# Self-loop scores merged on VectorE instead of written by eleven DMAs, and six edge batches moved from the output product to the counting stage

### Which function is being tuned?

```python
src = concat([edge_index[0], loop]); dst = concat([edge_index[1], loop])
msg = xl[src] + xr[dst]                         # 4 heads of 64
e = einsum('ehd,hd->eh', leaky_relu(msg, 0.2), att)
m = segment_max(e, dst)
p = exp(e - m[dst])
alpha = p / (segment_sum(p, dst) + 1e-16)
out = segment_sum(alpha[..., None] * xl[src], dst)
return out.reshape(n, 256) @ W_up
```

### What does the change do?

The eleven diagonal DMAs are gone. The table keeps -1e30 there unless the edge list has the cell, and `gat_phase` takes, for each tile and head, the larger of the table's cell and the loop score on the tile's own diagonal block: four `scalar_tensor_tensor` on 125 x 125 cells (every fourth float of a row), with a mask `aside` made once (0 on the diagonal, -4e30 off it). This is done for tile 0 ahead of the first maxima, for tile 1 inside the first iteration, and for tile t+2 at the end of iteration t. `loops` lives longer for it.

The first scatter waits for the fill itself, and the later ones for 11 fewer landings.

The counting now makes 30 steps, by tile 2, 4, 4, 3, 3, 3, 3, 3, 2, 3. The mixing still makes 48, six further on in the list (30 to 77), and the output is left with 78 to 83: two before the first part, three among the parts, and one in the first column slab's additions. `written` catches up from batch 30 instead of 24.

```diff
-COUNT_BATCHES = 24
+COUNTED = 2, 6, 10, 13, 16, 19, 22, 25, 27, 30
+COUNT_BATCHES = COUNTED[-1]
...
         k = EB * b + j
-        pool.wait_ge(self.s_sc, 16 * (T + 1) + 16 * k)
+        if k:
+            pool.wait_ge(self.s_sc, 16 * k)
+        else:
+            pool.wait_ge(self.fill.s_fill, self.fill.count)
...
-    def diagonal(self, pool):
-        pool.wait_ge(self.fill.s_fill, self.fill.count)
...
-            if 0 in done:
-                self.diagonal(pool)
...
-                    while todo.u < COUNT_BATCHES * (t + 1) // T:
+                    while todo.u < COUNTED[t]:
                         todo.step()
...
+        aside = ph.sb("aside", [R, R], F32)
...
+                def own_edge(t, a):
+
+                    cells = sc[t % DEEP][:, t * R:(t + 1) * R, a]
+                    return dve.scalar_tensor_tensor(cells, aside[:, :], loops[:, t, a:a + 1], cells, ALU.add, ALU.max)
+
+                def own_edges(t):
+                    if t < T:
+                        dve.wait_ge(s_sc[t % DEEP], LANDED * (t // DEEP + 1))
+                        for a in range(HEADS):
+                            ins = own_edge(t, a)
+                        tree(ins)
+
                 def first_maxima():
+                    tree(dve.tensor_scalar(aside[:, :], ident[0:R, 0:R], -1.0, -4.0 * NEG, ALU.add, ALU.mult))
                     dve.wait_ge(s_sc[0], LANDED)
+                    for a in range(HEADS):
+                        ins = own_edge(0, a)
+                    tree(ins)
...
                     weigh(t, 0)
+                    if t == 0:
+                        own_edges(1)
                     if 1 <= t <= T:
                         quotient(t - 1)
...
                         norm.rest_of_gate(dve)
+                    own_edges(t + 2)
```

More of the change, by code:

```diff
@@ L516, with __init__ @@
 class Edges:
-    def __init__(self, ph, src, dst, att, xl, xr, scores, loops, ring):
+    def __init__(self, ph, src, dst, att, xl, xr, scores, ring):
         self.src, self.dst, self.att, self.xl, self.xr = src, dst, att, xl, xr
-        self.scores, self.loops, self.fill = scores, loops, None
+        self.scores, self.fill = scores, None
         self.idx = ph.sb("idx", [P, 3, ET], I32)
@@ L594, in landed @@
     def landed(self, eng):
-        eng.wait_ge(self.s_sc, 16 * (T + 1) + 16 * ET)
+        eng.wait_ge(self.s_sc, 16 * ET)
     def gpsimd(self, pool, first, end):
@@ L1062, in keep, with gat_phase @@
         dve.tensor_reduce(self.prob[:, n, :], every, AX.X, ALU.add).then_inc(self.s_prob, 1)
-def gat_phase(nc, first, scores, at, xl, ident, w_up, bias, part, dst, normed, gate_w, prob_out):
+def gat_phase(nc, first, scores, loops, at, xl, ident, w_up, bias, part, dst, normed, gate_w, prob_out):
     with Phase(nc, "gat") as ph:
@@ L3890, in gps_kernel @@
             prob = ffn0.sb("prob", [R, T, E_N], F32)
+            loops = ffn0.sb("loops", [R, T, HEADS], F32)
             scored = Phase(nc, "scored")
@@ L3894, in gps_kernel @@
                 act = activations(layer)
-                loops = layer.sb("loops", [R, T, HEADS], F32)
                 with Phase(nc, "edge") as edge:
-                    edges = Edges(edge, src, dst, att, xl, xr, scores, loops, first.ring)
+                    edges = Edges(edge, src, dst, att, xl, xr, scores, first.ring)
                     begun = MixStart(edge, wq, wk, wv)
@@ L3917, in gps_kernel @@
                     run.__exit__(None, None, None)
-            gat_phase(nc, first, scores, at, xl, ident, w_up, bo, part, xs[0], y[0], gate0_w, prob)
+            gat_phase(nc, first, scores, loops, at, xl, ident, w_up, bo, part, xs[0], y[0], gate0_w, prob)
             ffn0.takes(scored)
```

### What does the profiler show before the change?

One profiled execution on the slowest core, in us unless ns is written; L12 is line 12 of the kernel. 1 busy time (PEld: TensorE's weight loads), 2 busy tenths in 40 slices (PEclk: granted clock), 3 DMA queues, 4 the chain that ended last, 5 costly groups with the idle time before them and its releaser, 6 DMA issues. The chain is left out here.

```text
span 2916.8 us, 51143 instructions
## 1 busy us (share of the span) xinstructions
PE 2650.6 (91%) x19410; PEld 2498.3 (86%) x19410; DVE 1606.5 (55%) x3217; ACT 959.2 (33%) x1921; POOL 791.1 (27%) x772
## 2 busy tenths in 40 slices
PE   6677899999886998699979999999999999999788
PEld 6455899999785997588869999999998999999577
DVE  7777687877635886655553222354546332225655
ACT  4566333333203653344431000244343120001243
POOL 0577767676641332122200000000000001100054
PEclk9888999999996998799989999999999999999889
DMA  8844433432739873477753101111113662224382
GB/s 251 277 119 115 127 98 92 116 101 81 213 103 231 221 190 108 111 199 207 187 128 94 46 30 53 37 55 39 55 31 118 169 169 77 66 70 123 115 283 74
DMA packets 202067, 362.90 MB, mean 124 GB/s; under 512 B 33654, under 2 KB 135246, under 8 KB 200595
## 3 DMA queue, kind: packets, MB, share of 16 engines
q1 hardware_dynamic: 164193, 277.59, 32.5%
q0 software_dynamic: 36112, 80.96, 11.0%
q10 hardware_dynamic: 1540, 1.30, 0.2%
HBM read 272.97 MB, written 98.15 MB: 127 GB/s over the span
## 5 line engine op out<-in xcount | busy, mean ns | idle before, releaser
L180 PE MATMUL mix_bank<-sums_w_hi,layer_act_hi 128*125 128x256 f32 x1280 | 360.1, 281 | 0.0
L181 PE MATMUL mix_bank<-sums_w_lo,layer_act_hi 128*125 128x256 f32 x1280 | 359.2, 281 | 0.0
L182 PE MATMUL mix_bank<-sums_w_hi,layer_act_lo 128*125 128x256 f32 x1280 | 358.7, 280 | 0.0
L3199 POOL TENSOR_TENSOR sage_add<-sage_add,sage_bias 125x256 f32<-125x256 f32 x40 | 29.4, 735 | 1185.6 <-DMA sage_add<-resid 1185.6
L180 PEld LDWEIGHTS mix_bank<-sums_w_hi,layer_act_hi 128*125 128x125 f32 x1280 | 237.6, 186 | 0.9
L181 PEld LDWEIGHTS mix_bank<-sums_w_lo,layer_act_hi 128*125 128x125 f32 x1280 | 237.8, 186 | 0.3
L182 PEld LDWEIGHTS mix_bank<-sums_w_hi,layer_act_lo 128*125 128x125 f32 x1280 | 237.9, 186 | 0.0
L579 POOL DMA_INDIRECT scores<-edge_e,edge_idx x168 | 175.9, 1047 | 145.3 <-DMA scores<-edge_e,edge_idx 104.8
L572 POOL DMA_INDIRECT scored_ring<-xl,edge_idx x168 | 175.9, 1047 | 141.8 <-issue 131.2
L572 POOL DMA_INDIRECT scored_ring<-xr,edge_idx x168 | 170.5, 1015 | 51.5 <-issue 49.1
L929 PE MATMUL count_pa<-count_hot_s,count_hot_d 125*125 125x416 bf16 (+1 forms) x624 | 133.1, 374 | 23.3 <-DVE count_hot_s L839 20.7
(11 more groups left out here) (630 smaller groups left out, 8561.9 us busy)
## 6 DMA issues: line engine op xcount, KB each, us to landing
ffn_raw<-in_L_ffn_w_dram SPq DMA_DIRECT2D x16, 2048.0 KB, 13.1
scores<-targets_hole SPq DMA_DIRECT2D x40, 546.9 KB
ffn_raw<-in_L_ffn_W_dram SPq DMA_DIRECT2D x16, 1024.0 KB, 6.3
gat_sc<-scores SPq DMA_DIRECT2D x6, 2187.5 KB
lasting_raw<-in_L_mix_w_qkv_dram SPq DMA_DIRECT2D x24, 512.0 KB, 3.9
scored_ring<-scores SPq DMA_DIRECT2D x4, 2187.5 KB
layer_slab<-in_L_gnn_W_neigh_dram SPq DMA_DIRECT2D x7, 1024.0 KB
layer_slab<-in_L_gnn_W_self_dram SPq DMA_DIRECT2D x7, 1024.0 KB
```

The lines of the kernel that those rows point to most:

```text
L180: pe.matmul(out, lhs[0], rhs[0], start=first, stop=False)
L181: pe.matmul(out, lhs[0], rhs[1], start=False, stop=False)
L182: return pe.matmul(out, lhs[1], rhs[0], start=False, stop=last)
```

### How fast was the old version?

| | |
|---|---|
| median of 3 runs | 2925.92 us (2915.75 to 2927.43) |
| the profiled execution, its time | 2918.5 us |
| its span, first to last instruction | 2916.8 us |
| mean granted TensorE clock | 0.952 of full speed |
| busy share of the span: PE, PEld, DVE, ACT, POOL | 91%, 86%, 55%, 33%, 27% |
| front, counting, mixing, output, edge attention | to about 88, 302, 729, 883 and 1115 us |

### What did the forecast say?

POOL's chain of gathers, scatters and landings was taken to set when the last batches can be computed. Mixing 31, output 4 - 12, attention 3 sum to +26 us, from 2925.9 to 2952 us; range 2921 to 2962.

### Did it help?

The edit cost 1.2% of the run time.

The changed kernel takes 2954.59 us (median of 4 runs, 2948.34 to 2956.27), the kernel before 2923.14 us in the same session (2915.75 to 2927.43). The ratio is 1.0118, 95% interval 1.0098 to 1.0139, about 34.5 us; the two medians lie 31.4 us apart. The profiled execution of the changed kernel takes 2953.51 us with a span of 2951.6 us at a mean clock of 0.945, so between the two profiled spans lie 34.8 us.

The account below looks back on a forecast made before the run.

Parts of the forecast that it names:

- the end of the mixing: Mixing ends where POOL lets it, 31 us later than before, with the counting's cost inside; bounds 20 and 37.
- the output: Output stage: about 4 us more waits for late gathers, 12 us back from TensorE's idle time and lower clock.
- the attention: Edge attention: four own-edge operations cost 1.7 us a tile, mostly covered by waits; 3 us in all, bounds 1 and 8.
- POOL's gain: POOL's gather and scatter chain: 18 us earlier at batch 72, as 6 + 6 + 6.
- (a): Gathers of batch 10: the 8.13 us ring-slot wait goes, some 2 come back; 6 us taken, bounds 4 and 8.
- (b): POOL before the first scatter: the diagonal's DMAs go, 6.1 us; a fill wait of up to 3 taken as 0.
- (c): POOL's catching-up scatters start six batches later, one pair fewer behind each gather of batches 36 to 77; 6 us gained.
- The counting: Six more edge steps between the counting's tiles, taken at full price: 13.5 us, plus 2 for the lower clock.
- the waits that I had foreseen in the last three slabs: Mixing: VectorE's edge steps wait for POOL's gathers, growing to 10 us and more.
- first rival: POOL keeps up: scatters' landing waits shrink by some 30 us, no mixing step waits; +1 or 2927 us, chance 0.22.
- third rival: Edge attention: VectorE waits for score tiles asked for earlier, 2 us in eight iterations; +42 or 2968 us, chance 0.07.

Follow-up runs that it names:

- Early steps: Kernel before, keeping its diagonal DMAs and 24 counting steps, with two more steps behind the second tile and fewer later; ratio 0.9996.
- merge alone: Changed kernel with the old 24 counting steps at their old places, so only the self loops' handling differs from before; ratio 1.0061.
- steps alone: Kernel before with only the thirty counting steps; POOL still writes the diagonal and the edge attention is as before; ratio 1.0068.
- all together: Against before: no diagonal DMAs, own-edge operations behind the first weighing, POOL's deviation ahead of its bias addition, 24 counting steps, more behind the second tile; ratio 1.0025.
- cheapest merge: Against before: no diagonal DMAs, own-edge operations at each iteration's end, POOL's deviation ahead of its bias addition, 24 counting steps, more behind the second tile; ratio 1.0023.
- zero products: Kernel before with thirty counting steps, TensorE also multiplying by the zero tile in the gaps between the counting's tiles; ratio to before 1.0083.
- thirty steps and bounds ahead: Changed kernel with POOL's deviation ahead of its bias addition and the next tile's loop bounds read ahead of the edge steps; ratio to before 1.0088.
- POOL swapped: Changed kernel with POOL's deviation moved ahead of the next tile's bias addition; ratio to before 1.0072.
- merge in the gap: Changed kernel with POOL's deviation ahead of its bias addition and the own-edge operations moved behind the next iteration's first weighing; ratio to before 1.0090.

### Why was the prediction right, and which terms were not?

**The whole.** Slower, +26 us forecast on the medians, 31 us measured there and 34.5 by the ratio; 2954.6 lies within the range. In the profiled executions the terms are 24.5 at the end of the mixing (I had 31), 9 given back by the output (8) and 19.4 in the attention (3). The first was 6.5 too high and the last 16.4 too low, so that the forecast came as near as it did is partly luck.

**POOL's gain** was 26 us at batch 72, not 18, and its parts were wrong. (a) Early steps alone gave 11, not 6. (b) The diagonal's 6.1 us can't be counted on: taking it away moved batch 72 by -6.1 (merge alone against before), by -0.7 to -6.1 (the four kernels that differ only in the attention, against steps alone), and by +7.9 and +6.9 (all together and cheapest merge against early steps). The scatters wait for landings right behind, 102.1 us in the changed kernel, 104.8 before, and may take the gain up there; no run shows why batch 72 came later in the last two. (c) Six more steps and the later catching-up gave some 14 on top (697.9 against 711.9), not 6.

**The counting** cost 21.9, not 15.5. The gaps between the blocks grew by 16.7, the blocks by 4.7, and they began 0.4 later. The six steps themselves are 13.5. A third step in one gap costs 3.3 us and not 2.25, since behind three steps the issue is 3.0 to 3.35 and not 2.06 (9.85 against 6.57 from block to block). The trace of the kernel before had it already, with 9.87 from block to block behind three steps; I had read a gap of two steps only. And the ten blocks take 132.5 us in sum instead of 127.8. The zero products show that the blocks' time hangs on the granted clock; here the clock took 4.7 and not 2.

**The end of the mixing** came 24.5 us later, not 31, because POOL was 8 us better. In the changed kernel POOL and VectorE arrive almost together: step 72 waits 1.44 us for its gathers, and without that wait the counting alone would have made it some 23 us late. So the waits that I had foreseen in the last three slabs are not there, and this trace alone does not tell which of the two sets the end. The run with thirty steps and bounds ahead does: with 9.7 us less of counting than in the run POOL swapped it has 6.7 us of waits for gathers, and step 72 is not 1 us earlier. To the eye the changed kernel is my first rival, "POOL keeps up"; but the counting's price was then 22 and not 15, which kept the time up.

**The output** gave back 9 net; I had +4 and -12. Three waits of 10.5 us in sum and TensorE at full clock in 780 to 842 are what I named.

**The attention** is the step that failed: 3 us, bounds 1 and 8, and 19.4 measured. Two of its readings were right. The operation alone is 0.37 us (1.49 for four; I took 0.42, or 1.7, between 1.2 and 2.1), and VectorE does have 1.5 us of slack in an iteration. What failed is that I priced it from rows of operations that ran alone, and never laid POOL's timeline beside the place. There POOL makes two additions of 3.8 us in sum, and the group grows to 4.6, 3.1 over the slack. TensorE set the iteration before; the two stretches, before and then changed, show it:

```profile
1043.00:1065.00 22.00, 21.86 (x186) 21.03 (x186) 19.17 (x38) 12.70 (x12) 8.39 (x4) 1.00 0.84 210
```

```profile
1021.00:1043.00 22.00, 21.86 (x186) 21.04 (x186) 21.56 (x37) 10.07 (x11) 8.53 (x4) 1.00 0.72 181
1043.00:1065.00 22.00, 19.70 (x124) 18.60 (x122) 18.62 (x39) 11.30 (x11) 5.12 (x3) 0.77 0.70 170
```

Before, TensorE is 21.86 of 22 us busy. In the changed kernel VectorE fills the iteration, 21.56 of 22, and where TensorE has to wait for `gat_res` its clock falls behind the wait. Its timeline there, and stretches of 4 us:

```profile
1045.79 0.49 PE L1376 MATMUL gat_pr<-all_ident,gat_res 125*128 125x125 f32 x2 [2.29 <-DVE gat_res L1249]
1046.08 4.31 PE L1367 MATMUL gat_po<-gat_vals,gat_wgt 125*125 125x66 f32 x20
```

```profile
1040.00:1044.00 4.00, 3.50 (x32) 3.26 (x31) 3.97 (x6) 1.22 (x3) 1.53 (x1) 1.00 0.99 300
1044.00:1048.00 4.00, 2.21 (x12) 2.21 (x13) 3.86 (x13) 2.13 (x2) 1.15 (x1) 0.76 1.02 245
1048.00:1052.00 4.00, 4.00 (x21) 4.00 (x21) 3.90 (x8) 1.75 (x2) 1.84 (x1) 0.50 1.08 191
1052.00:1056.00 4.00, 4.00 (x15) 3.50 (x15) 3.80 (x6) 1.08 (x1) 0.00 (x0) 0.50 0.84 171
1056.00:1060.00 4.00, 4.00 (x36) 3.90 (x36) 3.26 (x7) 3.36 (x3) 1.30 (x1) 0.96 0.66 245
```

Behind the wait of 2.29 us the clock goes from 1.00 to 0.50, the lower level of 1.2 GHz, and the 20 products that took 2.30 us one iteration before (at 1021.95) take 4.31. That makes every second iteration 26.7 instead of 24.1. My third rival had the place, slower in every iteration, but the wait for a tile as its cause; no steady iteration waits for a tile.

The Trainium skill has a rule for this, in "SBUF — State Buffer", section "SBUF: two separate sides": VectorE and GpSimd share one pair of ports, which an instruction of VectorE with two inputs in SBUF and one of GpSimd that reads SBUF hold in turn for the whole instruction. The runs agree: `own_edge` has both in SBUF, and its group of four is 1.5, 2.5 or 4.6 us beside nothing, 1.28 or 3.8 us of POOL, the operations that meet POOL's additions ending just behind them. `weigh`, with one input in PSUM, took 1.59 at 975.30 beside this row of POOL in the kernel before, and takes 1.59 without it, at 1042.52 in the changed kernel:

```profile
974.49 2.38 POOL L1150 TENSOR_TENSOR gat_rows<-gat_rows,gat_bias 125x1024 f32<-125x1024 f32 x1
```

That it is the ports and not another thing the two share is not shown: the merge with its mask in PSUM was not tried.

### What carries over to other kernels?

Price an operation by its row alone only after laying the neighbouring engine's timeline beside the place where it will stand; here a group of operations that read two tiles of SBUF cost three times its price beside GpSimd's additions, and already the group of 2.5 us against a slack of 1.5 made each iteration 0.5 us longer. Ask of a saved issue time whether the engine waits for a landing right behind it, since then it may save nothing. And before moving work ahead, see whether the chain that feeds it or the engine that does it sets the end: here ten microseconds saved on VectorE bought nothing.

### What did the runs show of the hardware?

Four operations of 0.37 us took up to 4.7 us beside 3.8 us of work on GpSimd; those that met it ended just behind GpSimd's own. In the edge attention a single wait of TensorE of 2.29 us in an otherwise full stretch was followed by 8 us at a granted clock of 0.50. With the merge in the gap one of 1.36 us was followed by 6 us at 0.50; of the five later ones of 1.05 to 1.06 us one was, too, and the others were not. Zero products in the gaps raised the clock of the counting from 0.81 to 0.90, and its blocks took 120.9 us instead of 131.8. Behind two edge steps VectorE lost 2.06 us of issue ahead of the next loop, behind three 3.0; with the loop's bounds read ahead of the steps it was 0.18 behind and 1.4 ahead of them.
